# Loading half of a kernel's weights from ScalarE's DMA queue instead of SyncE's

## The chip, the cores and the metric

The kernel runs on all 8 cores of one Trainium2 chip. Each core computes one batch element of the input and holds its own copy of the weights; nothing is exchanged between cores. The time is that of the slowest core, in device microseconds (us). Three runs of the kernel before gave 64.36, 64.31 and 63.89 us; their median is 64.31.

## The reference, cut to what matters

```python
x = L0_attn_x                                   # 8 x 512 x 128, one batch element per core
xn = layernorm(x)
# linear attention, 16 heads of 8
q, k, v = elu(xn@Wq+bq)+1, elu(xn@Wk+bk)+1, xn@Wv+bv
attn1 = causal_sum(q, k, v) / (causal_sum(q, k) + 1e-6) @ Wo + bo
# softmax attention with projections mixed over 16 experts
rw = softmax_over_active(relu(normalise(xn)@normalise(sim) - sigmoid(gates)))   # 512 x 16
q2, k2, v2 = [sum_e rw[:, e] * (xn @ proj[e]) for proj in (q_proj, k_proj, v_proj)]
attn2 = softmax(causal(q2 @ k2.T / 8)) @ v2
x + attn1 + sum_e rw[:, e] * (attn2 @ o_proj[e])
```

The routing weights rw depend on the tokens and on the small gate tensors alone. The expert projections (q, k and v together, 16 experts of 128 x 192 values) are the largest weights.

## The kernel before

Every core works on 512 tokens as four tiles of 128. All instructions are placed by hand, in one program for each engine; semaphores tie them together, and nothing is reordered at run time.

**Loads.** SyncE (SP) issues, in this order: the two halves of x (L308), the packed linear weights lin_pack (L310, 128 x 512 values, 256 KB), the expert weights in four parts of four experts each (L313, into `stage`, 384 KB a part), and out_pack with everything that the output side needs (L314, 776 KB). ScalarE (ACT) issues one load, gate_pack (L467, 99 KB: gate tensors, biases, identity, masks). Each load has its own semaphore. After L314, SP next waits for rw_t (L317), 14 us later. From then on it stores the routing weights to HBM, moves v_ones into v_blocks with 16 small transfers (L323), loads the routing weights back spread over the partitions (L331), and stores the output.

**ACT's order at the start.** After its load ACT computes the exponential of the gates (L469), then casts lin_pack to float16 (`lin_high`, L471, waits for lin_pack), then the transposed tokens (`xt_high` twice, L487), then the four expert parts (`w3_high(0)` to `w3_high(3)`, L482, each waits for its own part), and only then the exponential of the gate arguments (`gate_exp`, L493). Each value is kept as the sum of two float16 parts; the low parts of the weights are formed by GpSimd (POOL) behind the casts, `lin_low` (L374) and `w3_low` four times (L380), in the order of the parts.

**VectorE (DVE)** takes the statistics of x (L653), computes the sigmoid of the gates, normalises the tokens (L700), forms the low half of the transposed tokens (L719), and then the gate: arguments (L760), the two largest per token (L778), `weigh` (L785, waits for L493), and rw (L798). The readings of the expert products (L855 and L859 on DVE, L545 on ACT, added up on POOL, L390) need rw.

**TensorE (PE)** fills its waits at the start with small warm-up products (L1088), transposes the tokens (L1103), computes the gate logits, the projections and, from `y(0, 0)` on, one product per tile and pair of experts (L1076 to L1078); `y(0, 2n)` needs the low half of expert part n.

The functions that the diff touches are these.

Of the kernel before, what the change touches and what calls it, by code (L numbers as in the profile page):

```python
# [21 lines left out]

def build(nc, x_in, gate_in, lin_in, w3_in, out_in, out):
    _, T, D = x_in.shape
    _, E, W3 = w3_in.shape
    HD = W3 // 3
    NT = T // P
# [9 lines left out]
    W3_PARTS = 4  # L37
    EP = E // W3_PARTS
# [14 lines left out]
    with ctx:  # L53
        def sb(name, shape, dt=F32):
            return ctx.enter_context(nc.sbuf_tensor(name, shape, dt))

        def sem(name):
            return ctx.enter_context(nc.semaphore(name))
# [4 lines left out]
        lin_pack = sb("lin_pack", [P, lin_in.shape[1]])  # L63
        stage = sb("stage", [P, E, W3])
# [126 lines left out]
        lin_loaded = sem("lin_loaded")  # L191
        w3_loaded = [sem(f"w3_loaded{n}") for n in range(W3_PARTS)]
# [111 lines left out]
        @block.sync  # L304
        def _(sp):
            for n in range(2):
                tiles = slice(n * NT // 2, (n + 1) * NT // 2)
                sp.dma_start(x[:, tiles, :], x_in[0].rearrange("(i p) d -> p i d", p=P)[:, tiles, :])\  # L308
                  .then_inc(x_loaded[n], 16)
            sp.dma_start(lin_pack[:, :], lin_in).then_inc(lin_loaded, 16)  # L310
            for n in range(W3_PARTS):
                part = slice(n * EP, (n + 1) * EP)
                sp.dma_start(stage[:, part, :], w3_in[:, part, :]).then_inc(w3_loaded[n], 16)  # L313
            sp.dma_start(out_pack[:, :], out_in).then_inc(out_w_loaded, 16)  # L314

            sp.wait_ge(rw_t_ready, 1)
            sp.dma_start(rw_rows, rw_t[:, :]).then_inc(rw_rows_stored, 16)  # L317

            sp.wait_ge(v_ready, 1)
            sp.wait_ge(v_set, 2)  # L320
            for s in range(S4):
                for j in range(CT):
                    sp.dma_start(v_blocks[C * s:C * s + C, :, j, s, :, :], v_ones[C * j:C * j + C, :, s, :, :])\  # L323
                      .then_inc(v_moved, 16)

            sp.wait_ge(rw_rows_stored, 16)
            by_parity = rw_rows.rearrange("(a u) t -> u a t", u=2)
            for n in range(2):
                pairs = slice(n * PAIRS // 2, (n + 1) * PAIRS // 2)
                for u in range(2):  # L330
                    sp.dma_start(rw_spread[u * HD:(u + 1) * HD, pairs, :],  # L331
                                 by_parity[u:u + 1, pairs, :].broadcast_to([HD, PAIRS // 2, T]))\
                      .then_inc(rw_spread_ready[n], 16)

            sp.wait_ge(out_ready, NT - 1)
            sp.dma_start(out[0, 0:(NT - 1) * P].rearrange("(i p) d -> p i d", p=P), out_sb[:, 0:NT - 1, :])\
              .then_inc(out_stored, 16)
            sp.wait_ge(out_ready, NT)
            sp.dma_start(out[0, (NT - 1) * P:T], out_sb[:, NT - 1, :]).then_inc(out_stored, 16)
            sp.wait_ge(out_stored, 32)  # L340
# [124 lines left out]
        def _(act):  # L465
            a_ = nc.scalar
            act.dma_start(gate_pack[:, :], gate_in).then_inc(gate_loaded, 16)  # L467
            act.wait_ge(gate_loaded, 16)
            a_.activation(sig[:, 0, :], gates, ACT.Exp, scale=-1.0).then_inc(gates_exp, 1)  # L469
            act.wait_ge(lin_loaded, 16)  # L470
# [1011 lines left out]
```

## Time and profile before

| what | value |
|---|---|
| median of three runs | 64.31 us |
| the profiled execution | 64.58 us |
| its span, slowest core (core 2) | 62.5 us |
| spans of the other cores | 60.9 to 61.9 us |
| busy: PE, DVE, POOL, ACT | 55.4, 48.4, 41.3, 34.2 us |
| share of the expert weights' load in the chain that ended last | 16.9% |

The span runs from a core's first instruction to its last; the execution's time has 2.1 us around it. Queue rows such as SPq and ACTq show how long an engine's sequencer took to issue a DMA, not the transfer; the transfer ends with the landing, which is when its semaphore is complete.

### The profile page before, as it was taken

To read this page: it belongs to the slowest core of one execution; us is meant where nothing else is said; L and a number is where in the kernel's file an instruction comes from. 1 tells how busy PE (TensorE), PEld (TensorE's weight loads), DVE (VectorE), ACT (ScalarE), POOL (GpSimd) and SP (SyncE) were. 2 spreads that over 40 slices of the span, in tenths; PEclk is the share of its full clock that TensorE was granted. 3 is DMA by queue.
4 is the path that set the end of the run, shared out by engine and by line. 5 is a ranking of instruction groups with operands and counts; after the bars stand their busy time and mean duration, and the time that the engine had idled before them with its cause. 6 is when DMAs were issued, how large, how long until landed. Compare 5 with 4: busy or idle time off the path is not lost.

```text
span 62.5 us, 1746 instructions; the slowest of 8 cores (60.9 to 62.5 us)
## 1 busy us (share of the span) xinstructions
PE 55.4 (89%) x666; PEld 39.8 (64%) x666; DVE 48.4 (78%) x146; ACT 34.2 (55%) x84; POOL 41.3 (66%) x46
## 2 busy tenths in 40 slices
PE   4976999999889697975999999999999999999920
PEld 4956469347334243633967768666778789999910
DVE  2919936590889998999799999999999988538720
ACT  2510056558999568999404381769748575930000
POOL 6925974899918999199899779005798686391000
DMA  0545999982001121211152999981000000000031
GB/s 0 169 84 91 303 256 250 353 343 78 5 0 33 25 34 24 35 24 29 12 109 90 304 210 229 225 172 24 0 0 10 0 0 0 10 0 0 0 126 42
DMA packets 5527, 5.78 MB, mean 92 GB/s; under 512 B 2560, under 2 KB 3712, under 8 KB 5520
## 3 DMA queue, kind: packets, MB, share of 16 engines
q1 hardware_dynamic: 5376, 5.58, 35.1%
q8 instruction: 5, 0.08, 0.5%
q10 hardware_dynamic: 144, 0.10, 0.5%
q14 instruction: 2, 0.02, 0.1%
HBM read 5.09 MB, written 0.29 MB: 86 GB/s over the span
## 4 chain that ended last, share of the span: by engine, by line
PE 52%; DMA 17%; DVE 16%; issue 5%; SPq 4%; ACT 2%; DVEq 0%
DMA stage<-w_in 17%; PE out_ps L1316 7%; PE g_ps L1170 6%; PE y_ps L1076 5%; PE y_ps L1078 4%; PE y_ps L1077 4%; PE g_ps L1302 4%; PE g_ps L1178 4%; DVE acc_v L859 4%; PE g_ps L1326 3%; DVE q_groups L815 3%; PE g_ps L1236 2%; DVE k_t L804 2%; SPq L313 2%; DVE acc_v L855 2%
## 5 line engine op out<-in xcount | busy, mean ns | idle before, releaser
L390 POOL TENSOR_TENSOR acc_s<-acc_s,y_tmp 128x384 f32<-128x384 f32 x13 | 13.6, 1044 | 6.7 <-ACT y_tmp L545 6.1
L545 ACT ACTIVATE y_tmp<-y_ps,rw 128x192 f32<-128x192 f32 x26 | 9.3, 413 | 5.4 <-PE y_ps L1078 5.3
L1076 PE MATMUL y_ps<-w_hi,xt_hi 128*128 128x384 f16 x32 | 10.7, 335 | 1.0 <-DVE acc_v L855 0.6
L1077 PE MATMUL y_ps<-w_lo,xt_hi 128*128 128x384 f16 x32 | 10.5, 329 | 0.0
L1078 PE MATMUL y_ps<-w_hi,xt_lo 128*128 128x384 f16 x32 | 10.4, 326 | 0.0
L409 POOL TENSOR_TENSOR mixed_lo<-mixed,mixed_hi 128x512 f16<-128x512 f32 x6 | 6.9, 1159 | 2.8 <-ACT mixed_hi L567 2.8
L1088 PE MATMUL y_ps<-warm_bf 128*32 128x128 bf16 x64 | 7.9, 311 | 0.9 <-POOL warm_bf L346 0.9
L859 DVE SCALAR_TENSOR_TENSOR acc_v<-y_ps,rw,acc_v 128x192 f32<-128x192 f32 x22 | 8.1, 409 | 0.5 <-PE y_ps L1078 0.5
L1088 PEld LDWEIGHTS y_ps<-warm_bf 128*32 128x32 bf16 x64 | 6.4, 143 | 2.5 <-issue 1.6
L380 POOL TENSOR_TENSOR w_lo<-stage,w_hi 128x768 f16<-128x768 f32 x4 | 6.5, 1640 | 1.3 <-ACT w_hi L482 1.2
L1076 PEld LDWEIGHTS y_ps<-w_hi,xt_hi 128*128 128x128 f16 x32 | 3.1, 97 | 4.7 <-ACT y_tmp L545 1.8
L905 DVE TENSOR_TENSOR mixed<-rw_spread,g_ps 128x512 f32<-128x512 f32 (+1 forms) x10 | 5.3, 572 | 0.5 <-PE g_ps L1302 0.5
L1170 PE MATMUL g_ps<-q_groups,k_places 128*128 128x128 f32 x32 | 4.3, 281 | 0.7 <-DVE k_places L809 0.7
L1170 PEld LDWEIGHTS g_ps<-q_groups,k_places 128*128 128x128 f32 x32 | 3.9, 191 | 1.2 <-DVE k_places L809 1.1
L1078 PEld LDWEIGHTS y_ps<-w_hi,xt_lo 128*128 128x128 f16 x32 | 3.2, 100 | 2.2 <-issue 0.2
L482 ACT ACTIVATE w_hi<-stage 128x768 f16<-128x768 f32 x4 | 3.4, 841 | 2.1 <-DMA stage<-w_in 2.1
L1316 PE MATMUL out_ps<-eo_hi,mixed_hi 128*128 128x128 f16 x24 | 4.2, 219 | 0.0
L1316 PE MATMUL out_ps<-eo_lo,mixed_hi 128*128 128x128 f16 x24 | 4.2, 219 | 0.0
L1316 PE MATMUL out_ps<-eo_hi,mixed_lo 128*128 128x128 f16 x24 | 4.2, 219 | 0.0
L1077 PEld LDWEIGHTS y_ps<-w_lo,xt_hi 128*128 128x128 f16 x32 | 3.2, 99 | 0.9
L567 ACT ACTIVATE mixed_hi<-mixed 128x512 f16<-128x512 f32 x6 | 3.5, 626 | 0.2 <-DVE mixed L905 0.2
L545 ACT ACTIVATE acc_s<-y_ps,rw 128x192 f32<-128x192 f32 x8 | 2.9, 425 | 0.9 <-PE y_ps L1078 0.9
(171 smaller groups left out, 133.9 us busy)
## 6 DMA issues: line engine op xcount, KB each, us to landing
rw_spread<-rw_rows SPq DMA_DIRECT2D x4, 512.0 KB, 10.9
stage<-w_in SPq DMA_DIRECT2D x4, 384.0 KB, 9.4
out_pack<-out_pack_in SPq DMA_DIRECT2D x1, 776.0 KB, 11.9
v_blocks<-v_ones SPq DMA_DIRECT2D x16, 18.0 KB, 1.9
x<-x_in SPq DMA_DIRECT2D x2, 128.0 KB, 3.5
lin_pack<-lin_pack_in SPq DMA_DIRECT2D x1, 256.0 KB, 6.3
out<-out_sb SPq DMA_DIRECT2D x1, 192.0 KB, 2.1
gate_pack<-gate_pack_in ACTq DMA_DIRECT2D x1, 99.0 KB, 3.4
```

What stands on the lines that cost most here:

```text
L380: g.tensor_tensor(w3_lo[:, part, :], stage[:, part, :], w3_hi[:, part, :], ALU.subtract)\
L390: g.tensor_tensor(acc_s[:, i, :, :], acc_s[:, i, :, :], y_tmp[:, count % TMP, :, :], ALU.add)\
L409: g.tensor_tensor(mixed_lo[:, i, pairs, :], mixed[:, i, pairs, :], mixed_hi[:, i, pairs, :], ALU.subtract).then_inc(mixed_lo_ready, 1)
L545: a_.activation(dst, bank[:, u * W3:(u + 1) * W3], ACT.Copy, scale=rw[:, i, 2 * p + u:2 * p + u + 1]).then_inc(y_read["S"], 1)
L859: v.scalar_tensor_tensor(out=acc_v[:, i, u, :], in0=y, scalar=weight_of, in1=acc_v[:, i, u, :], op0=ALU.mult, op1=ALU.add)\
L905: v.tensor_tensor(mixed[:, i, pairs, :], rw_spread[:, pairs, i * P:(i + 1) * P], attn_ps[:, 0:P].unsqueeze(1).broadcast_to([P, n, P]), ALU ...
L1076: t_.matmul(dst, lh, rh, start=True, stop=False)
L1077: t_.matmul(dst, lh, rl, start=False, stop=False)
L1078: last = t_.matmul(dst, ll, rh, start=False, stop=True)
L1088: t_.matmul(y_ps[0][0:C, 0:P], warm_bf[:, :], warm_bf[:, 0:1].broadcast_to([P, P]), start=True, stop=True)
L1170: last = t_.matmul(tile(score_ps[i], j), k_places[:, c, :, :].rearrange("p s t -> p (s t)"), q_groups[:, c, :, :].rearrange("p g t -> p (g ...
L1316: last = t_.matmul(out_place(i), lhs[:, i, p, :], rhs[:, p, :], start=(i == 0 and p == 0 and lhs is mixed_hi and rhs is eo_hi), stop=False ...
```

## The change

lin_pack and the second and fourth expert parts are issued by ACT, right behind gate_pack; x, the first and third expert parts and out_pack stay with SP. Destinations, sizes, semaphores and every wait are the same.

```diff
@@ sync @@
-            sp.dma_start(lin_pack[:, :], lin_in).then_inc(lin_loaded, 16)
-            for n in range(W3_PARTS):
+            for n in range(0, W3_PARTS, 2):
                 part = slice(n * EP, (n + 1) * EP)
                 sp.dma_start(stage[:, part, :], w3_in[:, part, :]).then_inc(w3_loaded[n], 16)
             sp.dma_start(out_pack[:, :], out_in).then_inc(out_w_loaded, 16)
@@ scalar @@
             act.dma_start(gate_pack[:, :], gate_in).then_inc(gate_loaded, 16)
+            act.dma_start(lin_pack[:, :], lin_in).then_inc(lin_loaded, 16)
+            for n in range(1, W3_PARTS, 2):
+                part = slice(n * EP, (n + 1) * EP)
+                act.dma_start(stage[:, part, :], w3_in[:, part, :]).then_inc(w3_loaded[n], 16)
             act.wait_ge(gate_loaded, 16)
```

## Rows read from the trace of the kernel before

**Rows 1.** Spans of cores 0, 1 and 2, and their TensorE clock.

```profile
core 0: 60.9 us, clock 1.000
core 1: 61.8 us, clock 1.000
core 2: 62.5 us, clock 1.000
```

**Rows 2.** Chain of waits on core 2, longest piece: start us, us, what.

```profile
3.66 10.57 DMA stage<-w_in
```

**Rows 3.** Timeline of core 2: start us, us, engine, line, operation [idle before <-releaser].

```profile
14.24 0.84 ACT L482 ACTIVATE w_hi<-stage 128x768 f16<-128x768 f32 x1 [0.16 <-DMA stage<-w_in]
...
14.99 0.21 ACT L493 ACTIVATE g_ps<-gate_sb 128x64 f32<-128x64 f32 x1
...
15.71 0.22 DVE L785 SCALAR_TENSOR_TENSOR gate_sb<-found,g_ps 128x64 f32<-128x64 f32 x1 [1.67 <-ACT g_ps L493]
```

**Rows 4.** Timelines of cores 0 and 1, the same gate instruction.

```profile
14.06 0.22 DVE L785 SCALAR_TENSOR_TENSOR gate_sb<-found,g_ps 128x64 f32<-128x64 f32 x1 [1.51 <-ACT g_ps L493]
...
15.01 0.22 DVE L785 SCALAR_TENSOR_TENSOR gate_sb<-found,g_ps 128x64 f32<-128x64 f32 x1 [0.78 <-ACT g_ps L493]
```

**Rows 5.** Timeline of core 2, the DMA issues at the start.

```profile
0.74 0.44 ACTq L467 DMA_DIRECT2D gate_pack<-gate_pack_in  x1
0.74 0.94 SPq L308 DMA_DIRECT2D x<-x_in  x2
...
1.72 0.47 SPq L310 DMA_DIRECT2D lin_pack<-lin_pack_in  x1
2.23 1.85 SPq L313 DMA_DIRECT2D stage<-w_in  x4
...
4.13 2.14 SPq L314 DMA_DIRECT2D out_pack<-out_pack_in  x1
```

**Rows 6.** Page, DMA issues (KB each, median us to landing) and queues (packets, MB).

```profile
stage<-w_in SPq DMA_DIRECT2D x4, 384.0 KB, 9.4
out_pack<-out_pack_in SPq DMA_DIRECT2D x1, 776.0 KB, 11.9
...
lin_pack<-lin_pack_in SPq DMA_DIRECT2D x1, 256.0 KB, 6.3
...
gate_pack<-gate_pack_in ACTq DMA_DIRECT2D x1, 99.0 KB, 3.4
...
q10 hardware_dynamic: 144, 0.10, 0.5%
```

**Rows 7.** Landings of x on core 2, from its tile.

```profile
DMA to landing us min/median/max: 3.3/3.5/3.6
```

**Rows 8.** Core 2 by stretches; last two columns: DMA busy share, GB/s.

```profile
3.00:3.50 0.50, 0.50 (x8) 0.50 (x6) 0.09 (x4) 0.00 (x0) 0.50 (x1) 1.00 1.54 294
...
4.00:4.50 0.50, 0.29 (x3) 0.03 (x1) 0.12 (x1) 0.22 (x1) 0.00 (x0) 1.00 0.00 0
4.50:5.00 0.50, 0.00 (x0) 0.00 (x0) 0.50 (x5) 0.00 (x0) 0.00 (x0) 1.00 0.46 119
...
10.00:10.50 0.50, 0.50 (x8) 0.50 (x6) 0.45 (x2) 0.43 (x1) 0.00 (x0) 1.00 1.22 283
...
12.50:13.00 0.50, 0.50 (x3) 0.16 (x3) 0.47 (x6) 0.00 (x0) 0.50 (x1) 1.00 0.91 372
```

**Rows 9.** Timeline of core 2, the work before the gate.

```profile
1.21 1.28 ACT L469 ACT_TABLE_LOAD   x1 [1.21 <-PEq L1475]
...
4.21 0.22 ACT L469 ACTIVATE sig<-gate_pack 128x16 f32<-128x16 f32 x1 [1.72 <-DMA gate_pack<-gate_pack_in]
...
5.19 0.48 DVE L653 BATCH_NORM_STATS2 stats<-x 128x6 f32<-128x128 f32 x2
...
5.59 0.15 DVE L679 TENSOR_SCALAR sig<-sig 128x16 f32<-128x16 f32 x1
...
8.09 0.52 ACT L471 ACTIVATE lin_hi<-lin_pack 128x384 f16<-128x384 f32 x1 [3.67 <-DMA lin_pack<-lin_pack_in]
```

**Rows 10.** Timeline of core 2, POOL behind the expert parts.

```profile
12.43 4.98 POOL L380 TENSOR_TENSOR w_lo<-stage,w_hi 128x768 f16<-128x768 f32 x3 [0.28 <-ACT w_hi L482]
...
18.70 0.99 POOL L390 TENSOR_TENSOR acc_s<-acc_s,y_tmp 128x384 f32<-128x384 f32 x1 [1.30 <-ACT y_tmp L545]
...
21.07 1.72 POOL L415 TENSOR_TENSOR res<-x,out_pack 128x512 f32<-128x512 f32 x1
```

## The prediction

> **What bounds the kernel now.** I read the core spans first: no core shows a lowered TensorE clock on the die that ends last, and the cores differ by 1.6 us although they run the same program [rows 1]. The chain of waits of the slowest core says where to look: its longest piece by far is the transfer of the fourth expert part, issued at 3.66 and landed at 14.23 [rows 2]. The timeline tells what hangs on it. ACT takes its instructions in order, so the gate exponential (L493), whose argument has long been there, stands behind the cast of the fourth part: the cast starts at 14.24, the exponential at 14.99, and DVE's `weigh` (L785) starts at 15.71 after 1.67 us idle [rows 3]. All expert readings need what follows.
>
> Is this wait really worth its full length? The cores give the test. From the start of L785 to the end of the span core 2 takes 62.5 - 15.71 = 46.8 us, core 0 60.9 - 14.06 = 46.8, core 1 61.8 - 15.01 = 46.8 [rows 1, 3, 4]. What comes behind the gate is rigid, and the differences between cores are those of L785's start. So a microsecond by which the last expert part lands earlier or later is a microsecond of the kernel, until another input of L785 is the later one. How far that is can be read from DVE's idle time ahead of it: 1.67 us on core 2, 1.51 on core 0, but 0.78 on core 1 [rows 3, 4]. With all weights early, core 1 would still need 61.8 - 0.8 = 61.0, so the best span is about 61.0: a gain of 1.5 us at most.
>
> **The issues.** Four issues by SP in a row take 1.85 us, some 0.48 each with the gap between them [rows 5]. With lin_pack gone from SP, the first part is issued at 1.72 instead of 2.23 and the third at about 2.2 instead of 3.2. ACT has finished gate_pack's issue at 1.18 and issues lin_pack at 1.2 (before 1.72), the second part at 1.7 (before 2.7) and the fourth at 2.2 (before 3.66). ACT's own next work pays for it: three issues of 0.48 push its table load from 1.21 to about 2.6, its end to 3.9, and L469 waits for gate_pack until 4.21 anyway [rows 9]: nothing. If an issue on ACT is held up as out_pack's was (2.14 us instead of 0.44 [rows 5]), the table load ends at about 5.6 and the reader of L469, DVE's L679, moves from 5.59 to about 5.8; DVE has 1.67 us to spare before L785, so still nothing. SP is done 1.5 us earlier and waits until 18 us in any case: no gain.
>
> **When data starts.** Between 4.0 and 4.5 the DMA engines of core 2 move nothing, with five loads already issued; at 4.5 they start again, slowly [rows 8]. lin_pack, issued at 1.72, thus needs 2.8 us to its first bytes. The trace doesn't say what it waits for. If the delay counts from the issue, everything behind it starts 0.5 us earlier: -0.5. The ends: 0 if the pause has another cause, and -1.1 if ACT's queue is free of it and fills the whole pause. I take -0.5, as the only shift that the rows of the issues themselves carry.
>
> **Who is served in which order.** Before, SP's queue alone fixed it: lin_pack, four parts, then out_pack. The fourth part lands at 3.66 + 10.57 = 14.2 and out_pack at 4.13 + 11.9 = 16.0 [rows 2, 5, 6], so out_pack's 776 KB come after the fourth part and take 1.8 us. Nobody needs them before 21.07 [rows 10]. After the change this protection is gone: ACT's queue has lin_pack, part two and part four (1024 KB), SP's has parts one and three (768 KB) and then out_pack, which is now in competition with the part on which the kernel waits. What that costs depends on how an engine shares itself between two queues. gate_pack left 144 packets, its 128 rows and 16 completions [rows 6], so each of the 16 DMA engines has 8 rows of every such load. If an engine takes rows in turn from the two queues, ACT's 24 rows (8 of lin_pack, 8, 8) run against SP's 24 (8, 8 and out_pack's 8), and part four ends with out_pack: +1.8. ACT's queue has a start of 0.5 us, at the slow 119 GB/s of the restart [rows 8] 60 KB, two rows of lin_pack per engine; then 6 of out_pack's 8 rows are ahead of part four's end: 6/8 x 1.8 = +1.35. If an engine shares by bytes, ACT's 1024 KB run against 768 KB and 256 KB of out_pack: 256/776 x 1.8 = +0.6. If it served whole loads in turn, the order would be the old one: 0. The row that speaks is that of gate_pack beside x: issued in the same instant as the first half of x, gate_pack landed after 3.4 us, the half after 3.6 and the second half, issued 0.5 us later, after 3.3 [rows 5 to 7]. The smaller count of rows (8 against x's 16 of 512 bytes) finished first, and the gap of 0.2 us is nearer to rows in turn (8 more rows of 512 bytes, 64 KB at 294 GB/s [rows 8], 0.2 us) than to a whole load in turn (128 KB, 0.4). I take +1.35.
>
> That row speaks against a rule of the Trainium skill (DMA: Bandwidth & Descriptors, Queues, rings and completion order): an engine changes queues only after a whole packet, typically 9 to 17 descriptors, which would be the whole of a load's 8 rows and its completion. By it the old order stays and the sum would be the shift alone, -0.5.
>
> **The other parts.** lin_pack lands later by the rows of part one beside it (6 rows, 288 KB, 1.0 us at 283 GB/s) less 0.5: about 8.5, and with it L471 and the token casts; the fill-in products keep PE busy past 11 us, and DVE's spare 1.67 us take it: nothing. Part two is later by about 0.5 likewise; POOL's `w3_low` of part four then ends near its new start plus 1.7, and POOL has 1.30 us of idle time before its first y_add [rows 10], which moves with the gate: nothing.
>
> **Sum.** -0.5 + 1.35 = +0.85 on the slowest core. On the profiled execution: 64.58 + 0.85 = 65.43; the median of three runs lies 0.27 below that execution, so 65.2 us. Its own range is 64.9 to 66.1 (no shift with full competition: +1.8).
>
> **Rivals.** About 1% (0.64 us) is what a measurement of this kernel can tell from no change.
>
> *Little moves* (30%). Either whole loads in turn, 64.31 - 0.5 = 63.8, or bytes in turn, -0.5 + 0.6 = +0.1, 64.4. For it: the queues lead to the same 16 engines, which are the scarce thing from 6 to 14 us (283 GB/s at a full share [rows 8]). Against it: gate_pack's row. The Trainium skill (DMA: Bandwidth & Descriptors, Issuing engines are not separate DMA queues) states it outright: transfers interleave whoever starts them, and only issue time is saved.
>
> *Two queues move more* (32%), the case on the other side. Its place is the pause before 4.5 and the rate behind it. While two queues were being served, up to 3.5 us, the engines moved 294 GB/s in rows of 512 bytes; the expert parts, from one queue in rows of 3072 bytes, move 283 [rows 8]; out_pack later 372. Rows that large shouldn't be slower, so either one queue can't keep an engine full, or the parts' pitch in HBM holds them back, and two parts at once spread over it. If ACT's queue fills the pause (-1.1), lin_pack and part two are through before SP's part one starts, part four then ends with part three and out_pack no longer competes (order cost 0). It decides once ACT's head start exceeds some 8 rows per engine. Time: 64.31 - 1.1 = 63.2; with a higher rate as well it ends at the bound of core 1, 64.31 - 1.5 = 62.8. Against it: nothing in the trace shows a second queue behind a first small load starting sooner.
>
> *The change does nothing* because the issue isn't where I think: not credible, as the queue rows are explicit; it is in the 30%.
>
> **Numbers.** Slower case 38%, little 30%, faster 32%. Predicted 65.2. The range 63.0 to 65.8 leaves out the top of the first case (about 6%) and the last of the third (some 10%). Faster by over 1%: 0.32; within: 0.30; slower: 0.38; the first case's low end (64.9) falls on the border, and some of the second may fall beyond it, which cancel.
>
> **What would show it.** In the profile after: ACTq with four issues from 0.74 to about 2.6; the pause's end at about 4.0; the landing of part four at 14.2 + 0.85, and that of out_pack at most 0.5 behind it instead of 1.8; part three landing before part four; DVE's idle time ahead of L785 on core 2 at 2.5 us; 46.8 us from there to the end. The prediction is wrong if out_pack still lands 1.8 us behind part four (whole loads), if the pause is filled (ACT's queue moving data before 3.5), or if L785 is released by something other than L493.

## The result and the profile after

The changed kernel takes 65.27 us (four runs, 65.05 to 65.60), the kernel before beside it 64.14 (four runs, 63.89 to 64.36): a ratio of 1.018, 95% interval 1.012 to 1.025. A second series, run with the experiments, gave 65.06 against 64.15, 1.022 [1.013, 1.032]. So the change costs about 2%, some 1.1 us. Ratios, here and below, leave out executions in which neighbouring cores had a much lower granted clock or which took over 1.5% longer than the fastest of the same kernel; medians are over all runs, so they do not divide exactly to the ratios. The forecast was 65.2 in 63.0 to 65.8, with "slower" the likeliest case. The number was met; what made it was only in part what the forecast had said.

The spans of the cores, from the profile after (answers to [rows 1]; execution of 65.38 us):

```profile
core 0: 61.6 us, clock 0.999
core 1: 63.3 us, clock 0.946
core 2: 62.8 us, clock 0.944
core 3: 63.2 us, clock 1.000
...
core 6: 63.3 us, clock 0.946
```

Before, the slowest core had 62.5 us [rows 1] and the mean of the eight was 61.4; now it is 63.3 and 62.8 (cores 4, 5 and 7, not shown, have 63.0, 61.8 and 63.1). The slowest core lost 0.8 us, the average core 1.3. That alone shows that one core's sum can't be the whole story: eight cores run one program, and here they are late for different reasons.

**The core that the prediction worked on.** Timeline of core 2 after (start us, us, engine, line, operation [idle before <-releaser]; L485, L496, L763 and L788 are L482, L493, L760 and L785 of before), as in [rows 3]:

```profile
12.75 0.22 DVE L763 SCALAR_TENSOR_TENSOR gate_sb<-logits,out_ps 128x64 f32<-128x64 f32 x1
14.56 0.84 ACT L485 ACTIVATE w_hi<-stage 128x768 f16<-128x768 f32 x1 [1.11 <-DMA stage<-w_in]
...
16.03 0.22 DVE L788 SCALAR_TENSOR_TENSOR gate_sb<-found,g_ps 128x64 f32<-128x64 f32 x1 [2.04 <-ACT g_ps L496]
```

The argument is ready at 12.97, ACT waits for part four until 14.56, and DVE stands idle for 2.04 us. That is the wait that was forecast, grown from 1.67 to 2.04 (2.5 was forecast). Cores 5 and 6 show the same, with 1.17 and 1.48 us idle.

**A core that goes another way.** The same stretch of core 3:

```profile
7.92 0.49 DVE L656 BATCH_NORM_STATS2 stats<-x 128x6 f32<-128x128 f32 x2 [2.90 <-DMA x<-x_in]
...
15.35 0.84 ACT L485 ACTIVATE w_hi<-stage 128x768 f16<-128x768 f32 x1 [0.79 <-DMA stage<-w_in]
15.48 0.22 DVE L763 SCALAR_TENSOR_TENSOR gate_sb<-logits,out_ps 128x64 f32<-128x64 f32 x1
...
16.82 0.22 DVE L788 SCALAR_TENSOR_TENSOR gate_sb<-found,g_ps 128x64 f32<-128x64 f32 x1
```

L788 has no idle time at all. Its argument, L763, comes at 15.48; before, it came at 11.29 on this core and at 12.99 at the latest on any; the statistics of the second half of x are the start of this: they wait 2.90 us for a load and begin at 7.92. Before, no core began them later than 5.40, and core 2 did at 5.19 [rows 9]. Cores 0, 4 and 7 read the same way (statistics at 6.83, 8.01 and 7.36; L763 at 14.39, 15.57 and 14.90; no idle time ahead of L788). Nothing in the prediction spoke of this load.

**The landings.** Answers for x, then for parts two and four (issued at 1.74 and 2.25), then for out_pack (issued at 2.71), all of core 3 after; the last figure of x is its second half, issued at 1.23:

```profile
DMA to landing us min/median/max: 3.4/5.0/6.7
...
DMA to landing us min/median/max: 9.3/11.2/13.1
...
DMA to landing us min/median/max: 12.8/12.8/12.8
```

The second half lands at 1.23 + 6.7 = 7.9 us; before, both halves took 3.3 to 3.6 us on core 2 [rows 7] and the second one at most 3.9 on any core. A landing is that of the last row: from 5.5 to 8.0 us only 13 of the 512 rows of x (512 bytes each) were still to move on this core. Why these few came so late was not looked into. Part four lands at 2.25 + 13.1 = 15.3 and out_pack at 2.71 + 12.8 = 15.5: together. On core 2 it is 14.5 and 14.8. On core 0 it is not so:

```profile
DMA to landing us min/median/max: 8.7/9.6/10.5
...
DMA to landing us min/median/max: 11.7/11.7/11.7
```

Part four at 2.25 + 10.5 = 12.7, out_pack at 14.4, 1.7 us behind it, as on core 2 before (1.8).

Over the eight cores the median landing of part four was 13.1 us before and is 14.4 now.

**When data moves.** Windows of core 2 after (columns as in [rows 8], the last is GB/s):

```profile
4.00:4.50 0.50, 0.30 (x3) 0.03 (x1) 0.50 (x5) 0.23 (x2) 0.00 (x0) 1.00 0.91 113
4.50:5.00 0.50, 0.32 (x7) 0.32 (x8) 0.27 (x3) 0.00 (x0) 0.08 (x1) 1.00 0.04 14
```

and of core 3:

```profile
3.00:3.50 0.50, 0.50 (x8) 0.50 (x6) 0.08 (x3) 0.50 (x1) 0.50 (x1) 1.00 0.94 125
3.50:4.00 0.50, 0.50 (x8) 0.50 (x5) 0.00 (x0) 0.50 (x1) 0.04 (x1) 1.00 1.12 105
4.00:4.50 0.50, 0.29 (x3) 0.03 (x1) 0.38 (x2) 0.23 (x2) 0.00 (x0) 1.00 0.57 29
...
5.00:5.50 0.50, 0.50 (x8) 0.50 (x9) 0.02 (x1) 0.00 (x0) 0.33 (x1) 1.00 1.54 353
```

On core 2 the pause that stood at 4.0 to 4.5 [rows 8] stands at 4.5 to 5.0. ACT's lin_pack got its data ahead of it, but the pause did not end sooner, and the last load, out_pack, landed at about the same time as before: 14.8 us after and 15.0 before (medians of the eight cores). Core 3 moved only 125, 105 and 29 GB/s from 3.0 to 4.5 us while core 2 had 260, 332 and 113; the sums from 2.0 to 4.5 are 333 and 598 KB. The 355 KB of gate_pack and x were therefore not all in on core 3 before the pause, though they were nearly so before the change (346 KB from 2.0 to 4.0), and on core 2 they were, with most of lin_pack. That splits the cores into those whose x is late (0, 3, 4, 7) and the others.

**Issues** of core 2 after (answer to [rows 5]):

```profile
1.21 0.50 ACTq L467 DMA_DIRECT2D lin_pack<-lin_pack_in  x1
1.73 0.94 SPq L312 DMA_DIRECT2D stage<-w_in  x2
1.74 0.96 ACTq L470 DMA_DIRECT2D stage<-w_in  x2
2.71 0.43 SPq L313 DMA_DIRECT2D out_pack<-out_pack_in  x1
```

These are as forecast to 0.1 us. Put beside x's second half, they hold the clue: it is issued at 1.23, in the same instant as lin_pack, where before lin_pack came 0.5 us behind it on the same queue.

**Core 1** is a third kind. Part one landed there only at 1.73 + 8.89 = 10.6 us, POOL's w_low of part one comes behind it, and PE waits: its timeline, then its windows:

```profile
13.26 0.50 PE L1079 MATMUL y_ps<-w_hi,xt_hi 128*128 128x384 f16 x1 [2.20 <-POOL w_lo L379]
...
12.00:14.00 2.00, 0.74 (x3) 0.41 (x4) 0.54 (x7) 1.23 (x3) 2.00 (x2) 0.56 0.62 236
...
18.00:20.00 2.00, 2.00 (x12) 1.19 (x11) 0.01 (x1) 1.19 (x4) 0.00 (x0) 0.74 0.00 0
```

L788 starts at 15.19, hardly later than the 15.01 of before [rows 4], yet the span ends at 63.3: 48.1 us from there instead of 46.8. PE idled from 11.06 to 13.26 us; the granted clock fell to 0.50 (1.2 GHz) at about 12.2 and was back at 1.00 (2.4 GHz) only at about 19. Cores 2, 5 and 6 had the lower clock earlier, from 7.2 to 8.5 us on, and on core 2 it cost nothing: 46.8 us from L788 to the end.

So there are three kinds of delay, and the slowest cores of this execution are of all three: core 1 (clock), core 6 (part four, 1.48 us idle) and core 3 (late x) end within 0.1 us of each other.

### The profile page after: what moved, and what is told of

It reads as the page before. It is cut to its first block, busy times and chain, and to the rows that moved or that the text cites. A ratio compares the mean times of both kernels' runs of the same rounds, so it can differ in the third digit from the quotient of the medians.

```text
span 63.3 us, 1746 instructions; the slowest of 8 cores (61.6 to 63.3 us)
## 1 busy us (share of the span) xinstructions
PE 54.6 (86%) x666; PEld 39.9 (63%) x666; DVE 48.4 (76%) x146; ACT 34.3 (54%) x84; POOL 41.4 (65%) x46
## 4 chain that ended last, share of the span: by engine, by line
PE 59%; DMA 14%; DVE 13%; issue 4%; POOL 3%; SPq 1%; ACT 1%
DMA stage<-w_in 14%; PE out_ps L1319 7%; PE g_ps L1173 6%; PE y_ps L1079 6%; PE y_ps L1081 5%; PE y_ps L1080 5%; DVE acc_v L862 5%; PE g_ps L1305 4%; PE g_ps L1181 4%; PE g_ps L1329 3%; POOL w_lo L379 3%; PE g_ps L1239 2%; DVE q_groups L818 2%; PE g_ps L1298 2%; PE g_ps L1228 2%
## 5 line engine op out<-in xcount | busy, mean ns | idle before, releaser
L1080 PE MATMUL y_ps<-w_lo,xt_hi 128*128 128x384 f16 x32 | 11.0, 345 | 0.0
L1081 PE MATMUL y_ps<-w_hi,xt_lo 128*128 128x384 f16 x32 | 11.0, 345 | 0.0
L1091 PE MATMUL y_ps<-warm_bf 128*32 128x128 bf16 x64 | 6.5, 272 | 0.9 <-POOL warm_bf L345 0.9
L1091 PEld LDWEIGHTS y_ps<-warm_bf 128*32 128x32 bf16 x64 | 5.4, 125 | 1.7 <-POOL warm_bf L345 0.9
L485 ACT ACTIVATE w_hi<-stage 128x768 f16<-128x768 f32 x4 | 3.2, 834 | 3.0 <-DMA stage<-w_in 3.0
## 6 DMA issues: line engine op xcount, KB each, us to landing
out_pack<-out_pack_in SPq DMA_DIRECT2D x1, 776.0 KB, 12.1
```

The lines of the kernel that those rows point to most:

```text
L1080: t_.matmul(dst, lh, rl, start=False, stop=False)
L1081: last = t_.matmul(dst, ll, rh, start=False, stop=True)
L1091: t_.matmul(y_ps[0][0:C, 0:P], warm_bf[:, :], warm_bf[:, 0:1].broadcast_to([P, P]), start=True, stop=True)
```

## The experiments

All times are medians of four or more runs, set against the kernel before on the same chip.

**Theories.** A: the second half of x, now beside lin_pack, comes late and with it the gate argument. B: part four comes late because out_pack competes with it (the prediction). The later of the two would decide on each core. Lines of kernel.py shift by a few with each edit; the instructions are named as in the kernel before where it matters.

### Each half of the change alone

```diff
 kernel before, lin_pack alone moved
 SP:  -            sp.dma_start(lin_pack[:, :], lin_in).then_inc(lin_loaded, 16)
 ACT: +            act.dma_start(lin_pack[:, :], lin_in).then_inc(lin_loaded, 16)
```

> Only lin_pack moves to ACT's queue; the four expert parts and out_pack stay on SP's in the old order. Theory (rows in turn, and only what stands in the other queue hurts): lin_pack's 8 rows per engine can delay the second half of x by little, lin_pack lands near 6 us instead of 7.2 to 8, the fourth part no longer has it ahead and lands earlier; 62.9 to 63.9 us, faster than before by about 1%. Rival (moving loads to the second queue costs in itself, whichever load it is): 64.5 or more.

64.64 against 63.60: 1.013 [1.006, 1.020], slower, where a gain of 1% was expected. Core 3, the slowest:

```profile
7.66 0.49 DVE L653 BATCH_NORM_STATS2 stats<-x 128x6 f32<-128x128 f32 x2 [2.83 <-DMA x<-x_in]
...
12.01 3.03 ACT L482 ACTIVATE w_hi<-stage 128x768 f16<-128x768 f32 x4
15.22 0.22 DVE L760 SCALAR_TENSOR_TENSOR gate_sb<-logits,out_ps 128x64 f32<-128x64 f32 x1
...
16.50 0.22 DVE L785 SCALAR_TENSOR_TENSOR gate_sb<-found,g_ps 128x64 f32<-128x64 f32 x1
```

Here all parts and out_pack stay on SP in their old order, and the four casts (3.03 us) run without a wait for a part. Still L785 starts at 16.50, because the statistics of x began at 7.66. This is theory A by itself, and worth most of the change's loss. It also shows that lin_pack lands with x's second half: 7.8 us and 7.6 us on this core. The weights themselves come sooner here: part four at 12.3 us and out_pack at 14.1 (medians of the eight cores), against 13.1 and 15.0 before.

The other half: parts two and four to ACT, lin_pack left with SP behind x.

```diff
 ACT: +            for n in range(1, W3_PARTS, 2):
 ACT: +                act.dma_start(stage[:, part, :], w3_in[:, part, :]).then_inc(w3_loaded[n], 16)
 SP:  -            for n in range(W3_PARTS):
 SP:  +            for n in range(0, W3_PARTS, 2):
```

> Only the second and fourth expert parts move to ACT's queue; lin_pack stays on SP's. Theory: part two and part four compete with the second half of x, with lin_pack and with out_pack; x's second half lands late on some cores (beyond 5.5 us), out_pack within 0.6 us of part four; 65.0 to 66 us, as the full change or slower. Rival (lin_pack beside x is what costs): about as before, 64.1.

65.90 against 63.60: 1.034 [1.030, 1.039], the worse of the two, as expected. Now part two (384 KB) is the load issued beside x's second half, and this lands at 6.8 to 8.3 us on cores 0 to 3; part two lands at 6.9 to 7.7, within 0.8 us of it. Whatever is issued beside the half drags it along, and the larger load drags it further (on cores 0 to 3 the half landed at 5.6 to 7.6 us beside lin_pack). lin_pack, needed before the parts, lands at 9.0 to 10.3 on these cores, behind both (8.1 or less before).

### out_pack held back until part four is in

```diff
 on the changed kernel, SP
+            sp.wait_ge(w3_loaded[3], 16)
             sp.dma_start(out_pack[:, :], out_in).then_inc(out_w_loaded, 16)
```

> The full change, but SP issues out_pack only once the fourth part has landed. If the recorded step is the whole story (out_pack competes with part four), the 1.1 us come back: 64.1 or less, and part four lands 1 to 1.3 us earlier. If the late second half of x is what sets the slowest cores (rival), part four lands earlier but the time stays at 64.8 to 65.3.

65.01 against 63.60: 1.022 [1.017, 1.028]. Nothing came back, although the competition is gone: the recorded step alone had promised 64.1 or less, the late x 64.8 to 65.3. Core 1, one of the slowest:

```profile
7.41 0.48 DVE L657 BATCH_NORM_STATS2 stats<-x 128x6 f32<-128x128 f32 x2 [2.40 <-DMA x<-x_in]
11.76 3.03 ACT L486 ACTIVATE w_hi<-stage 128x768 f16<-128x768 f32 x4
12.16 0.33 SPq L314 DMA_DIRECT2D out_pack<-out_pack_in  x1
...
16.25 0.22 DVE L789 SCALAR_TENSOR_TENSOR gate_sb<-found,g_ps 128x64 f32<-128x64 f32 x1
```

Part four was in at 12.1 (SP's issue follows it) and all four casts run in one piece; L789 (L785 of before) waits for the argument. Over the eight cores part four landed at 11.7 to 12.3 us, median 12.1, against 14.4 in the changed kernel and 13.1 before. B is removed, A stays, and the time stays.

### x first, everything of ACT's after it

```diff
 on the changed kernel, ACT
+            act.wait_ge(x_loaded[1], 16)
             act.dma_start(lin_pack[:, :], lin_in).then_inc(lin_loaded, 16)
```

> The full change, but ACT issues lin_pack and its two parts only when the second half of x has landed (some 4 us). If the late second half of x sets the slowest cores, it lands before 5.2 us on every core and the time falls to about 64.3; the competition of out_pack with part four stays and is now larger, as ACT's queue starts 2 to 3 us later (rival: 65.5 or more, DVE's gate waiting for the cast of part four on all cores).

69.23 against 63.60: 1.089 [1.082, 1.095]. The expected 64.3 was far off; the rival's "65.5 or more" holds the number, but not for its reason, as DVE did not wait for part four. Core 1 (issues, then the landings of lin_pack and of out_pack):

```profile
2.70 0.43 SPq L313 DMA_DIRECT2D out_pack<-out_pack_in  x1
4.89 0.34 ACTq L468 DMA_DIRECT2D lin_pack<-lin_pack_in  x1
...
DMA to landing us min/median/max: 8.4/8.4/8.4
...
DMA to landing us min/median/max: 10.3/10.3/10.3
```

The packets of the two queues on that core from 5 to 9 us (q1 is SP's queue, q10 ACT's; packets, MB, share of 16 engines; ACT's has no line, it moved nothing), then those of core 2 of the changed kernel from 6 to 11 us, where the parts were issued in pairs:

```profile
q1 hardware_dynamic: 304, 1.00, 90.1%
...
q1 hardware_dynamic: 251, 0.76, 52.5%
q10 hardware_dynamic: 232, 0.65, 44.4%
```

x is on time (3.3 and 3.6 us after issue), but lin_pack, the first load of ACT's queue after the wait, lands at 4.89 + 8.4 = 13.3 us, behind part one, part three and even out_pack (2.70 + 10.3 = 13.0), which had been issued earlier on the other queue. ACT casts lin_pack ahead of the tokens, so the gate's argument comes only at 17.51 us. By rows in turn lin_pack's 8 rows per engine should have passed among the first 8 rows that SP's queue still had. They didn't: in 4 us not one packet of ACT's queue moved. All eight cores land lin_pack behind out_pack, by 0.2 to 0.5 us. Loads that are issued together are shared nearly packet by packet, as the last two lines show; this load, issued late, waited for what had been issued before it on the other queue.

The Trainium skill (DMA: Bandwidth & Descriptors, Queues, rings and completion order) has an engine go round the queues that have work for it and change after a packet of several descriptors. By that, this lin_pack would have passed ahead of part three and out_pack, and here it didn't.

### Taking A away

A can't be taken away by waiting, as the last run showed. So the front is freed of x's second half: tiles 2 and 3 are normalised from the first half's data. The load is made as ever, and only the residual sum waits for it. Tiles 2 and 3 then hold other values than they should, so the output is wrong; sizes and work are the same.

```diff
-                dve.wait_ge(x_loaded[i // (NT // 2)], 16)
-                v.bn_stats(stats[:, i, :], x[:, i, :])
+                dve.wait_ge(x_loaded[0], 16)
+                v.bn_stats(stats[:, i, :], x[:, i % 2, :])
 ...             # likewise in normalise; the residual sum gets the wait for x_loaded[1]
```

Five kernels: the changed one again, this edit on it, this edit and out_pack held, and this edit on the kernel before as a control; the third once more with new runs.

> The changed kernel itself once more, as the partner of the next three. Both theories: 1.5 to 2.3% slower than before.

> The full change with the same loads, but tiles 2 and 3 are normalised from the first half of x, so nothing before the residual waits for the second half (the output differs for that reason). Theory A (the late second half of x sets the slowest cores): 0.6 to 1.2 us faster than the full change, and DVE's gate instruction is released by the gate exponential behind the cast of part four on every core. Theory B (the recorded one: out_pack beside part four is the cost, the late x falls into DVE's spare time): no more than 0.3 us faster.

> As e6, and out_pack is issued only when part four has landed. With both causes taken away the full change should be no slower than before: 63.6 or less on the scale where before is 63.6. Theory A: e6 and e7 both recover much; theory B: only e7 recovers (1 us or more against e6). If neither does, a third cause (expert parts late as a whole, PE at a lower granted clock) is left.

> The kernel before with the same edit as e6: nothing before the residual waits for the second half of x (the output differs for that reason). A control: the fourth part sets the time there, so both theories say no change, within 0.3 us of before.

> e7 once more, as its runs scattered: the full change without the early wait for x's second half (the output differs) and with out_pack held back until part four has landed. If the two causes are all there is, 0.98 to 1.00 of before; if the expert parts are late as a whole, 1.01 or more.

| kernel | A | B | median, us | ratio to before |
|---|---|---|---|---|
| changed | there | there | 65.06 | 1.022 [1.013, 1.032] |
| changed, out_pack held (above) | there | gone | 65.01 | 1.022 [1.017, 1.028] |
| changed, no wait for x's second half | gone | there | 64.45 | 1.013 [1.003, 1.022] |
| changed, both | gone | gone | 63.07 to 63.41 (5 of 13 runs) | 0.991 [0.986, 0.996] |
| before, no wait for the second half | - | - | 63.59 | 0.997 [0.991, 1.003] |

The rows come from three series on three chips, in which the kernel before had 63.60 (second row), 64.15 and 64.02 us (fourth row); the ratios can be compared, the times can't.

The kernel with both gone needs a caution. Of its 13 runs in two series, five took 63.07 to 63.41 us, two 64.6 and 64.7, and six 66.8 to 68.5; in those six, one or two pairs of neighbouring cores ended at 64.7 to 66.4 us with a mean clock of 0.84 to 0.87. The kernel before showed one such run in 40. The 0.991 rests on three of the nine runs of the second series (63.07, 63.25 and 63.41); as a version of the kernel it would be worse than the one before, and whether the edit brings the lost clock on was not tested.

With A alone gone, B is seen by itself. Core 2 of that kernel:

```profile
11.23 0.22 DVE L764 SCALAR_TENSOR_TENSOR gate_sb<-logits,out_ps 128x64 f32<-128x64 f32 x1
...
14.16 0.84 ACT L486 ACTIVATE w_hi<-stage 128x768 f16<-128x768 f32 x1 [1.19 <-DMA stage<-w_in]
15.61 0.22 DVE L789 SCALAR_TENSOR_TENSOR gate_sb<-found,g_ps 128x64 f32<-128x64 f32 x1 [3.14 <-ACT g_ps L497]
```

The argument is early, part four late, and DVE idles 3.14 us ahead of L789. Against the control, which has the same edit and was run beside it, the kernel with B alone takes 64.45 instead of 63.59 us, 1.4% more. In two of its runs (64.30 and 64.47 us) the slowest core had a mean granted clock of 0.918 and 0.945, so part of what B costs may come by the clock, as on core 1 of the changed kernel; that was not taken apart. The expectation of theory A held (0.6 us less than the changed kernel, and DVE idle ahead of the gate instruction on every core), that of theory B (no more than 0.3 us less) did not. With both gone, the slowest core (6) has

```profile
core 6: 61.2 us, clock 0.972
...
14.16 0.22 DVE L790 SCALAR_TENSOR_TENSOR gate_sb<-found,g_ps 128x64 f32<-128x64 f32 x1 [1.87 <-ACT g_ps L498]
```

against L785 at 15.71 and 62.5 us before [rows 1, 3]. The table is that of a maximum, not of a sum: taking B away gives 0.0%, taking A away 0.9%, both together 3.1%. Underneath may lie a gain of up to 0.9% that neither can show alone. It is not clear of the edit itself, as the control lies at 0.997 and the two intervals overlap.

### out_pack late, on the other queue

Is B a matter of two queues, or of two loads close together? On the kernel before, ACT issues out_pack behind the cast of lin_pack, at 7 to 8 us.

```diff
 SP:  -            sp.dma_start(out_pack[:, :], out_in).then_inc(out_w_loaded, 16)
 ACT:              a_.activation(lin_hi[:, :], lin_w, ACT.Copy).then_inc(lin_hi_ready, 1)
 ACT: +            act.dma_start(out_pack[:, :], out_in).then_inc(out_w_loaded, 16)
```

> The kernel before, but out_pack is issued by ACT right behind the cast of lin_pack, some 8 us in, when the last three expert parts stand in SP's queue. It prices out_pack's competition by itself. Rows in turn: out_pack's rows go between those of part two, all of its 776 KB are ahead of part four, part four lands about 1.8 us later and the time rises by about 1.8 us. Order of arrival (what was issued first over both queues is served first): part four keeps its landing, out_pack lands last, the time is that of before plus at most 0.4 for the issue on ACT.

64.86 against 64.02: 1.015 [1.004, 1.026], between the two expectations (1.8 us more, or at most 0.4). Core 0, then core 5, and the queues' packets on core 5 from 8 to 11 us:

```profile
7.19 0.34 ACTq L471 DMA_DIRECT2D out_pack<-out_pack_in  x1
12.13 0.84 ACT L482 ACTIVATE w_hi<-stage 128x768 f16<-128x768 f32 x1 [0.41 <-DMA stage<-w_in]
```

```profile
7.57 0.34 ACTq L471 DMA_DIRECT2D out_pack<-out_pack_in  x1
15.33 0.84 ACT L482 ACTIVATE w_hi<-stage 128x768 f16<-128x768 f32 x1 [1.97 <-DMA stage<-w_in]
...
q1 hardware_dynamic: 336, 0.92, 98.2%
q10 hardware_dynamic: 1, 0.01, 0.5%
```

On core 0 part four is cast at 12.13 and out_pack lands at 7.19 + 6.9 = 14.1, in the order of issue. On core 5 part four comes at 15.3, together with out_pack (7.57 + 7.9 = 15.5), and that core's 63.6 us end the execution. Yet core 5 too kept the order of issue for the bulk: from 8 to 11 us, with out_pack waiting in ACT's queue, 336 of 337 packets were SP's. Part four and out_pack meet only in the last packets, after 11 us, and a landing is that of the last one. Why the last packets of part four were so late on this core stays open. In a kernel timed by its slowest core, one such core is enough.

### The pause

x in one load instead of two makes lin_pack the second load of SP's queue.

```diff
-            for n in range(2): ... sp.dma_start(x[:, tiles, :], ...).then_inc(x_loaded[n], 16)
+            sp.dma_start(x[:, :, :], x_in[0].rearrange("(i p) d -> p i d", p=P)).then_inc(x_loaded[0], 16)
 ...             # the statistics of all tiles wait for x_loaded[0]
```

> The kernel before with x in a single load of 256 KB, so that lin_pack is the second load of SP's queue and not the third. If the pause of the DMA engines (no data between about 3.5 and 4.5 us) belongs to the third load of a queue, lin_pack's data comes before it, lin_pack lands near 6 us instead of 7 to 8, and the parts land up to 0.8 us earlier. If it belongs to the time or to the rows moved, the landing of lin_pack shifts by the 0.5 us of the one issue less at most. The first tokens' statistics start some 0.3 us later. Time 63.3 to 64.2 either way.

63.71 against 64.02: 0.998 [0.993, 1.002], no change. Core 0, a window and the gate instruction (L785 of before):

```profile
4.50:5.00 0.50, 0.12 (x3) 0.12 (x4) 0.50 (x6) 0.00 (x0) 0.00 (x0) 1.00 0.00 0
...
13.77 0.22 DVE L782 SCALAR_TENSOR_TENSOR gate_sb<-found,g_ps 128x64 f32<-128x64 f32 x1
```

lin_pack now moves nearly all its data ahead of the pause and lands at 5.9 us on this core; the pause stands in front of most of part one, at the same time of day. In this kernel, the one before and the changed one it stands roughly ahead of the third load of SP's queue, but not strictly: on core 1 before, the third load moved 98 GB/s from 4.0 to 4.5 us, while core 2 moved nothing [rows 8]. What the pause waits for stays open.

The parts are earlier: part four landed at 11.6 to 12.2 us on the eight cores, against 12.6 to 14.2 before. Little is gained, as the gate's argument became the later input: all of x now comes in one landing, the statistics of tiles 2 and 3 start at 4.8 to 6.1 us instead of 4.4 to 5.4, and on seven of the eight cores DVE no longer idles ahead of the gate instruction. It is the same maximum again, from the other side.

### A version that might have won

The halves of x first on each queue, gate_pack second on ACT, all weights on SP.

```diff
 SP:   sp.dma_start(x[:, 0:2, :], ...)    # then lin_pack, the parts, out_pack
 ACT: +act.dma_start(x[:, 2:4, :], ...)   # then gate_pack
```

> A candidate for better than both: the halves of x are the first load of each queue, gate_pack the second of ACT's, and all weights stay in SP's queue, each issued 0.5 us earlier. No weight competes with x for more than gate_pack's 99 KB, nothing competes with the fourth part. If the issues and the queue's second load are what helps, part four lands 0.5 to 1 us earlier and the time is 63.0 to 63.6, 0.5 to 1 us under before. If lin_pack again holds up x or gate_pack, the gate's argument comes late and the time is 64 to 65.

65.52 against 64.02: 1.031 [1.024, 1.038], above both expectations. Core 1:

```profile
8.36 0.22 ACT L469 ACTIVATE sig<-gate_pack 128x16 f32<-128x16 f32 x1 [5.29 <-DMA gate_pack<-gate_pack_in]
```

The small load has changed, the effect has not: gate_pack, 99 KB, issued at 1.27 beside lin_pack, needs 7.1 us on this core and 5.7 or more on the others of its die, where it needed 3.4 beside x's first half [rows 6]. Here it is even later than its neighbour: lin_pack landed at 5.5 us on core 1, gate_pack at 8.3. None of these versions that computes with all of x at the front beats the kernel before; x in one load comes nearest, at 0.998 with 1 inside its interval.

## Why the prediction was right in its number and only partly in its reasons

- **The bound** (L785 released by the gate exponential behind part four's cast): right, for the kernel before. 46.8 us from there to the end held on cores 2, 6 and 7 (46.8, 46.9, 46.9). It did not hold on core 1 (48.1), whose PE had idled into the lower clock, nor quite on cores 0, 3, 4 and 5 (45.9 to 46.4); what shortens it there was not looked into.
- **Issues**: right, to 0.1 us.
- **The shift, -0.5**: its reason missed, its size too small. The pause ended at about 4.5 to 5.2 us, not at 4.0, and the last load was in at the old time. A gain for part four does lie beneath, and it is larger: with out_pack held, part four landed at 12.1 us against 13.1 before (medians of the eight cores of one execution each), -1.0. Since the pause did not end sooner, it more likely comes from lin_pack's data moving ahead of the pause, as with x in one load, where part four also landed at 12.1; that is argued, not shown.
- **Rows in turn, +1.35**: the competition is there, and larger: part four lands at 14.4 us with it and at 12.1 without, +2.3. Out_pack landed 0.2 to 0.5 us behind part four on cores 2, 3, 4, 5 and 6, as forecast, and 0.9 to 1.7 behind it on cores 7, 1 and 0. Both terms were too small, and their sum is off by less: +1.3 for the landing of part four (median of the cores; on core 2, of which the forecast spoke, +0.3) against +0.85 forecast. In the time, B by itself costs 1.3% (0.8 us) over the kernel before. As a rule for two queues, rows in turn holds for loads issued together (251 and 232 packets of the two queues from 6 to 11 us) and fell for a later one: the late lin_pack of the fourth experiment was served behind what had been issued before it. The row on which it rested (gate_pack beside x's first half, 0.2 us apart [rows 5, 7]) can't tell the two apart, as these loads were issued in the same instant.
- **"The other parts: nothing"**: this is the step that failed. lin_pack was costed as late by 0.5 us; on cores 1, 2, 5 and 6 it came sooner (its cast starts at 5.9 to 6.1 instead of 7.5 to 8.1), and what came late was x, the load beside it, which the prediction never costed. Its own reading of gate_pack's row would have said so: if a load beside another finishes with it, x's second half must wait for lin_pack's 256 KB. Before, the half landed 2.4 to 3.5 us ahead of lin_pack; after, on seven of eight cores, within some 0.2 us of it (core 1: 1.1 ahead). At 7.9 to 8.0 us on cores 3 and 4 it is 2.8 us behind the latest core of before (5.1), more than the 1.67 us of spare time on which the step relied.
- **Sum and range**: +0.85 on the slowest core, +0.8 measured, but from core 2 before to cores 1 and 6 after; core 2 itself lost 0.3. The median time rose by 1.1 us. The agreement is in part luck: two terms of the sum were off in opposite directions, and a cause that the sum leaves out is by itself as large as the whole loss. Had only B existed the loss would have been 1.3%; A alone gives 2.2%, and both together are no more than the later one on each core.
- **Rivals**: "two queues move more" fell: the pause stayed and no window looked at after the change shows a rate that lasts above the old one. "Little moves" fell by the time. The Trainium skill (DMA: Bandwidth & Descriptors, Issuing engines are not separate DMA queues) states that loads interleave whoever starts them. The trace agrees for loads issued together, as x and lin_pack; the cost is that the interleaving undoes the order in which one queue had served them. The same section has a second issuing engine save the time of issuing and nothing else; here the kernel became 1.8% slower by it.

## What to carry to other kernels

In the profile before, a single DMA queue is a priority list: on all eight cores SP's loads landed in the order of their issue. Moving half of the weights to a second queue brought the last of them in hardly sooner (14.8 instead of 15.0 us) but puts the first of them beside whatever the other queue issues at that moment, and the smaller, more urgent one of the pair then lands with the larger. So cost every early load of the front chain, not only the one that the chain of waits names, and do it for each core: an instruction that joins two chains hides one late input behind the other, and taking away one cause alone may show nothing.

## What the runs showed of the hardware

- Two loads issued within 0.05 us of each other on two queues mostly land nearly together: x's second half (128 KB) with lin_pack (7.6 and 7.8 us in the run with lin_pack alone moved), and within 0.8 us of part two on cores 0 to 3. The exceptions are single cores: x 1.1 us ahead of lin_pack on core 1 of the changed kernel, gate_pack (99 KB, 7.1 us) 2.8 us behind lin_pack on core 1 of the last experiment.
- A load issued 2.2 us after another on the other queue waits for it: lin_pack at 4.89, landed 13.3, out_pack at 2.70, landed 13.0, and 304 to 0 packets from 5 to 9 us. Issued 4 us apart, two loads still met in their last packets on one core and landed within 0.2 us (15.3 and 15.5). Why, stays open.
- A landing can hang on a few rows: on core 3 of the changed kernel 13 of the 512 rows of x moved after 5.5 us, and its second half landed at 7.9.
- On core 2 before no data moved from 4.0 to 4.5 us, with five loads issued; on core 1 before it was 98 GB/s. Pauses of this kind stand between 3.5 and 5.2 us on most cores of the kernel before, the changed one and the one with x in one load.
- Neighbouring cores had different rates at the same time: core 3 had 125, 105 and 29 GB/s from 3.0 to 4.5 us while core 2 had 260, 332 and 113, and from 5.0 to 6.0 us 353 and 199 against 131 and 117. Whether they share something wasn't tested.
- After PE idle time of 2.20 us on core 1 the granted clock was 0.50 for some 7 us; with L788 all but on time, that core's end still moved by 1.5 us.
